# 1/sqrt(var + eps) on GpSimd: one power in place of a bit guess and two cubic steps

## What was changed

`root` on POOL becomes three instructions: a power with exponent -0.5, read from a tile that is set once, and the two that make -mean/sqrt(var + eps). It serves groups 2 to 4 and units 0 to 7. DVE makes the bit guess only where it also runs the cubic steps (groups 0 and 1, unit 8); elsewhere it only adds eps. The counts of the semaphores follow. Nothing else moves.

```diff
+        mhalf = sb1("mhalf", [P, 4])
...
-        ROOT0, ROOT = 11, 14
+        ROOT0, ROOT = 11, 3
...
             def root(rs, mv, lo, hi, n, done):
-
-                v, y, h, f, nm = (rs[:, c, lo:hi] for c in range(5))
-                n = [ROOT * n]
-
-                def then(ins):
-                    n[0] += 1
-                    ins.then_inc(done, 1)
-                    pool.wait_ge(done, n[0])
-
-                for _ in range(2):
-                    then(pool.tensor_tensor(h, y, y, ALU.mult))
-                    then(pool.tensor_tensor(h, h, v, ALU.mult))
-                    then(pool.tensor_scalar(f, h, 3 / 8, -10 / 8, ALU.mult, ALU.add))
-                    then(pool.tensor_tensor(f, f, h, ALU.mult))
-                    then(pool.tensor_scalar(f, f, 15 / 8, None, ALU.add))
-                    then(pool.tensor_tensor(y, y, f, ALU.mult))
-                then(pool.tensor_tensor(nm, mv[:, lo:hi, 0], y, ALU.mult))
-                then(pool.tensor_scalar(nm, nm, -1.0, None, ALU.mult))
+                v, y, nm = rs[:, 0, lo:hi], rs[:, 1, lo:hi], rs[:, 4, lo:hi]
+                pool.tensor_tensor(y, v, mhalf[:, 0:hi - lo], ALU.pow).then_inc(done, 1)
+                pool.wait_ge(done, ROOT * n + 1)
+                pool.tensor_tensor(nm, mv[:, lo:hi, 0], y, ALU.mult).then_inc(done, 1)
+                pool.wait_ge(done, ROOT * n + 2)
+                pool.tensor_scalar(nm, nm, -1.0, None, ALU.mult).then_inc(done, 1)
 
             def root_rows(n):
-                pool.wait_ge(guess1, 2 * (n + 1))
+                if n == 2:
+                    pool.memset(mhalf[:, :], -0.5).then_inc(half, 1)
+                    pool.wait_ge(half, 1)
+                pool.wait_ge(guess1, n + 3)
                 root(rs1, mv1, *GROUPS[n], n - 2, root1)
 
             def root_unit(p):
-                pool.wait_ge(guess2, 2 * (p + 1))
+                pool.wait_ge(guess2, p + 1)
                 root(rs2, mv2, *UNITS[p], p, root2)
...
-            def guess(rs, mv, lo, hi, n, done):
+            def add_eps(rs, mv, lo, hi, done):
                 dve.tensor_scalar(rs[:, 0, lo:hi], mv[:, lo:hi, 1], EPS, None, ALU.add).then_inc(done, 1)
-                dve.wait_ge(done, 2 * n + 1)
+
+            def first_guess(rs, lo, hi, n, done):
+                dve.wait_ge(done, n)
                 dve.tensor_scalar(rs[:, 1, lo:hi].bitcast(I32), rs[:, 0, lo:hi].bitcast(I32), -0.5,
                                   float(0x5F3759DF), ALU.mult, ALU.add).then_inc(done, 1)
...
-                guess(rs1, mv1, lo, hi, n, guess1)
+                add_eps(rs1, mv1, lo, hi, guess1)
+                if n < 2:
+                    first_guess(rs1, lo, hi, 2 * n + 1, guess1)
...
-                guess(rs2, mv2, lo, hi, p, guess2)
+                add_eps(rs2, mv2, lo, hi, guess2)
+                if p == LAST:
+                    first_guess(rs2, lo, hi, LAST + 1, guess2)
```

More of the change, by code:

```diff
@@ L199, in build @@
         ln1, ln2, guess1, guess2 = sem("ln1"), sem("ln2"), sem("guess1"), sem("guess2")
-        root0, root1, root2, root3 = sem("root0"), sem("root1"), sem("root2"), sem("root3")
+        root0, root1, root2, root3, half = sem("root0"), sem("root1"), sem("root2"), sem("root3"), sem("half")
         norm1, norm2, q_last = sem("norm1"), sem("norm2"), sem("q_last")
@@ L1355, in root_last @@
             def root_last():
-                dve.wait_ge(guess2, 2 * LAST + 2)
+                dve.wait_ge(guess2, LAST + 2)
                 root(rs2, mv2, B - 1, B, 0, root3)
```

## The program it belongs to

```
x = x + attention(layernorm(x), ctx, ctx)     # 32 query heads, 8 key/value heads, 8 wide
x = x + ffn(layernorm(x), gate_w, w1, w2, w3) # 8 experts, the best 2 of each row
layernorm(x) = (x - mean) / sqrt(var + 1e-5)
```

## Baseline

| | us |
|---|---|
| median of 3 runs | 445.28 |
| lowest and highest | 444.84, 445.86 |
| the profiled execution | 443.68 |
| its span | 441.8 |
| busy in the span: PE, DVE, ACT, POOL | 355.9, 233.6, 196.7, 183.6 |

### One profiled run, no edit

The page is one execution under the profiler, slowest core; times in us unless marked ns, Lnnn a source line. Parts: engine busy times, 40 slices in busy tenths (PEclk is TensorE's granted clock), DMA queues, the critical chain, the costliest instruction groups (busy, mean ns, idle before and its releaser), DMA issues.

```text
span 441.8 us, 8620 instructions
## 1 busy us (share of the span) xinstructions
PE 355.9 (81%) x2255; PEld 255.9 (58%) x2256; DVE 233.6 (53%) x659; ACT 196.7 (45%) x397; POOL 183.6 (42%) x361
## 2 busy tenths in 40 slices
PE   0177878798888879833059999999999999999991
PEld 0054444455445445222038888888888888888870
DVE  6777786888787776558943222233232222333320
ACT  3325768686777657859022223222222332322220
POOL 6662263377655746476301232322222332222232
PEclk9989999999999998975559999999999999999997
DMA  6676798968876785853412333333333333333222
GB/s 204 148 156 128 216 222 202 225 151 208 202 180 183 185 218 165 282 170 107 144 48 37 61 50 49 48 50 57 48 51 57 48 48 48 52 54 48 36 24 24
DMA packets 46209, 51.16 MB, mean 116 GB/s; under 512 B 18659, under 2 KB 39267, under 8 KB 46179
## 3 DMA queue, kind: packets, MB, share of 16 engines
q1 hardware_dynamic: 37299, 39.64, 35.3%
q0 software_dynamic: 7152, 9.34, 13.5%
q10 hardware_dynamic: 1728, 1.82, 1.3%
HBM read 31.51 MB, written 16.69 MB: 109 GB/s over the span
## 4 chain that ended last, share of the span: by engine, by line
PE 53%; DMA 16%; DVE 8%; issue 8%; POOL 8%; SPq 3%; ACT 2%; POOLq 1%; ACTq 0%
PE bank L898 25%; PE bank L916 15%; DMA qst<-negT 10%; PE bank L908 4%; DVE wlo L1306 3%; POOL slots_d L545 3%; DMA rows<-rows 2%; PE bank L886 2%; PE bank L720 2%; PE bank L697 1%; SPq L315 1%; DMA qst<-qparts_d 1%; PE bank L694 1%; POOL x L516 1%; PE bank L733 1%
## 5 line engine op out<-in xcount | busy, mean ns | idle before, releaser
L660 POOL DMA_INDIRECT out_rows<-ys,meta x39 | 60.9, 1561 | 155.6 <-DVE ys L1537 145.3
L1251 DVE TENSOR_REDUCE negm<-bank 128x4 f32<-128x512 f32 x128 | 83.9, 680 | 25.0 <-PE bank L697 23.5
L1530 DVE TENSOR_TENSOR gat<-bank,sil 128x512 f32<-128x512 f32 x39 | 27.0, 692 | 112.8 <-PE bank L898 112.8
L967 ACT ACTIVATE prob<-bank 128x512 f32<-128x512 f32 x128 | 73.1, 597 | 26.7 <-PE bank L720 23.6
L916 PE MATMUL bank<-w,gT 128*128 x312 | 73.9, 380 | 0.8 <-ACT gT L1171 0.8
L1165 ACT ACTIVATE sil<-bank 128x512 f32<-128x512 f32 x39 | 23.3, 597 | 105.9 <-PE bank L898 105.9
L720 PE MATMUL bank<-qst,kst 128*128 128x512 bf16 x128 | 49.0, 387 | 20.8 <-DMA qst<-negT 18.8
L898 PE MATMUL bank<-whi,xhi 128*128 x156 | 60.3, 468 | 1.2 <-ACT xhi L1159 1.2
L916 PEld LDWEIGHTS bank<-w,gT 128*128 128x128 f32 x312 | 56.3, 190 | 7.1 <-issue 1.0
L697 PEld LDWEIGHTS bank<-kst,qst 125*128 125x128 bf16 x512 | 41.5, 102 | 23.3 <-issue 2.8
L697 PE MATMUL bank<-kst,qst 125*128 125x128 bf16 x512 | 51.8, 227 | 0.0
(11 more groups left out here) (121 smaller groups left out, 474.5 us busy)
## 6 DMA issues: line engine op xcount, KB each, us to landing
xs<-slots_d SPq DMA_DIRECT2D x39, 129.0 KB, 2.0
w<-in_w1T SPq DMA_DIRECT2D x8, 512.0 KB
w<-in_w3T SPq DMA_DIRECT2D x8, 512.0 KB
w<-in_w2T SPq DMA_DIRECT2D x8, 512.0 KB
qparts_d<-qp SPq DMA_DIRECT2D x16, 192.0 KB, 4.9
qst<-qparts_d SPq DMA_DIRECT2D x16, 192.0 KB
qst<-qparts_d SPq DMA_DIRECT2D x16, 128.0 KB
vblk<-in_v SPq DMA_DIRECT2D x16, 128.0 KB
```

Of the source, the lines that this page charges most:

```text
L660: pool.indirect_dma_start(out, IndirectOffsetOnAxis(ap=meta[:, r4, 0:1].bitcast(I32), axis=0), ys[:, r4, :], None, compute_op=ALU.add).the ...
L967: act.activation(prob[:, k, :], ps_e[k % 2][:, :], ACT.Exp, scale=SCALE).then_inc(exp_done, 1)
L1251: dve.tensor_reduce(negm[:, b % 2, g * G:(g + 1) * G], ps_s[(8 * b + g) % 3][:, :].rearrange("p (h t) -> p h t", h=G), AX.X, ALU.max, nega ...
L1530: dve.tensor_tensor(gat[:, u, :], ps_h3[u][:, :], sil, ALU.mult).then_inc(g_done, 1)
```

## Timing with the edit

The kernel now needs 0.69% less time.

| | before | after |
|---|---|---|
| median of 16 runs each, us | 444.69 (441.68 to 449.35) | 441.17 (438.14 to 451.75) |
| ratio, 95% interval | | 0.9931 (0.9907 to 0.9955) |
| profiled execution, us | 443.68 | 440.44 |
| its span, us | 441.8 | 438.6 |
| its mean granted clock | 0.943 | 0.939 |

The change makes the kernel 3.1 us faster by the ratio (0.69% of 444.69; by the interval 2.0 to 4.1) and 3.5 us by the medians. Forecast were 3.8 us. The profiled pair differs by 3.2 us.

What follows compares the result with a forecast made beforehand. PE runs 39 expert tiles at a fixed pace, so only their start, 224.68 us, can move, through waits for POOL's roots. Tail 2.5 + packed stretch 1.3 = 3.8 us, from 445.28 to 441.5 us; 8 in 10 range 439.5 to 448.

Steps and rivals of the forecast that it cites:

- likeliest case: Whole kernel: 3.8 us gained, to 441.5 us, its own range 440 to 443; chance 0.50.
- Cost of an edit: POOL's roots: twelve of 14 instructions go (3.4 us), one power of duration p comes in; a root saves 3.3 - p.
- The tail: Unit 7's short root lets batch 15's sum start at 196.56 in place of 199.06, so PE's tiles start 2.5 us earlier.
- Token copy and wait: Tail on POOL: with power duration p, root, token copy and wait end at 196.2, before `att` at 196.52.
- The packed stretch: 86 to 107 us, POOL without a hole: first transposes 0.65 us earlier, second 1.7; three quarters, 1.3 us, gained.
- It moves along if it takes as long as before: Transfer of the transposed maxima, awaited 1.70 us at 115.54: starts with the transpose, so shifts with it if equally long.
- Roots that are worth nothing: Group 2, 3 and units 0, 2 to 6: hidden, nothing gained; at most under 3 us if a cover is gone.
- (a): Only one of the tail and packed stretch gains arrives: 2.3 us gained, 443.0 us; chance 0.15.
- (b): First power, at group 2, is delayed because its code isn't where GpSimd can run it: 444.4 us; chance 0.10.
- (c): Power's time grows steeply with its elements, 1.5 us each: 2.7 us slower, 448.0; decides from about 1 us; chance 0.20.
- (d): Nothing moves because the roots are hidden after all: 445.3 us; chance 0.05.

Runs made afterwards that it cites:

- e1: The changed kernel run again without an edit; ratio 0.9856 to the kernel before, median 444.41 us.
- e2: Kernel before with the power only in unit 7's root, the old root elsewhere on POOL; ratio 0.9947, median 444.13 us.
- e4: Changed kernel with row tiles of their own for batches 14 and 15, so the token copy waits for no one; ratio 0.9885 to the kernel before.
- e5_old_slots: Kernel before, without the power, with row tiles of their own for batches 14 and 15; ratio 0.9996, median 444.49 us.
- e11: Kernel before with twelve more multiplies (3.3 us) in each of two roots, unit 1 and group 4; ratio 1.0131, median 450.02 us.
- e3: Kernel before with the power in groups 2 to 4 and units 0 to 6, the old root for unit 7; ratio 0.9931, median 442.60 us.
- e6: Changed kernel with own tiles for batches 14 and 15 and batch 14's sum ahead of unit 5's scatters; ratio 0.9847 to the kernel before.
- e9: Changed kernel with scratch powers and multiplies of 1 to 32 elements; only profiled: a power takes about 1.6, 2.9, 5.4 us at 8, 16, 32.
- e12: The same kernel as e6 on another chip; ratio 0.9828 to the kernel before, median 440.61 us.
- e10: Kernel before, without the power, with own tiles for batches 14 and 15 and batch 14's sum ahead of unit 5's scatters; ratio 0.9975, median 442.42 us.
- e5_doubled: Kernel before with twelve more multiplies (3.3 us) in each of nine roots, groups 3 and 4 and units 0 to 6; ratio 1.0609, median 470.74 us.

## Afterwards

### Why the prediction was right, and where not

**The whole.** 3.1 us measured against 3.8 forecast, inside the likeliest case. But the split was wrong: both gains were forecast too high (2.5 us for 0.75, and 1.3 for 0.5, in the profiled pair), a third of 1.7 us was put at nothing, and that these errors made up for each other was luck.

**Cost of an edit: right in its form, low in its fixed part.** 0.4, 0.6 and 1.0 us were forecast for 1, 2 and 4 elements; 0.58, 0.73, 1.05 it is. The forecast had 0.2 us an element, from a guess of a hundred steps, on top of 0.2; the slope is 0.16, and 0.42 us stand ahead of it. DVE loses eleven guesses, not ten (659 instructions before, 648 after), of 0.15 us each.

**The tail: the failed step.** "Token copy and wait take it to 195.8 + p = 196.2. Then `att` is last." The wait was counted as if it cost nothing because it had cost nothing behind a long root. It is for a landing that comes 3.5 to 3.9 us after the last scatter leaves POOL (e1, e2, after), and this path is nearly as long as the old root was: 0.75 us of gain are left in the profiled pair, 1.1 in e2. With it taken away the step holds: 2.34 us (e4 against e5_old_slots) for 2.5. Nothing else of the tail was off: from the sum of batch 15 to the tiles it is 25.4 to 25.6 us in every kernel, and ACT's old wait of 2.53 us for the root is gone, but its normalization of batch 14 has the same wait for unit 5's scatters in the code, and starts with the token copy (timeline of ACT, after; the releaser is not named):

```profile
195.58 0.60 ACT L1023 ACTIVATE rows<-x,rs 128x256 f32<-128x256 f32 x1 [2.12 <-issue]
```

**The packed stretch: its bound is shown, its gain is smaller than forecast.** e11 shows POOL as its bound (5.8 of 6.6 us). Both waits of PE for `negp` went, as said, and POOL had the first split ready 0.95 us earlier (97.70 in place of 98.65) where 0.65 were forecast. But PE came late to it in this profile, by the 1.42 us that it stood at 95.56, and neither pair of transposes was earlier: +0.58 and +0.23, where the forecast had -0.65 and -1.7. What all profiles agree on is the time between the two: 7.84 to 7.88 us in the six others and the changed kernel with short roots (e1, e3, e4, e6, e9, e12), 8.08 to 8.65 with long ones (before, e2, e5_old_slots, e10), so 0.2 to 0.8 us, where the forecast had 1.05; at the second pair it is now DVE that PE waits for. The transfer behind it took 6.6 to 7.4 us from its issue to its first use in six profiles with short roots, 7.9 to 8.1 in three with long ones, but 8.4 in e9. "It moves along if it takes as long as before" was thus wrong on the good side in most of them. Unit 1's scatters are issued some 3 us earlier with short roots, which may keep them out of its way; that was not tried. At the end of the stretch, at the sum of batch 7, the profiled pair is 0.5 us apart, not 1.3.

**"Roots that are worth nothing": wrong for the units.** The roots of units 2 to 6 sit on a chain (root, ACT's rows, exponentials, PE) that e5_doubled shows to be tight against delay, and unit 4's scatters at 169.89 waited 0.91 us for a root, that of unit 5. With shorter roots those waits, 1.5 us on ACT in all, are gone. Unit 6's root and the scatters behind the row copy were judged rightly: the copy does hold them, longer than before (4.60 us against 2.21). What the units' roots are worth can be read between the sums of batches 7 and 13, behind the packed stretch, if profiles are compared that have the same time at half clock there. With 3.4 us of it, those with long roots take 57.33, 57.24 and 56.44 us (before, e5_old_slots, e11), those with short ones 55.65, 55.95 and 56.48 (after, e4, e9). With none it is 56.07 and 55.95 (e2, e10) against 54.01 (e6). By the averages that is 1 us with such a fall of the clock, 2 without one (from a single short profile), and 1.7 in the profiled pair, where the forecast had nothing, with under 3 us as its bound.

**What stays open.** Which of the waits there, ACT's or the transfers', gives back how much: differences between single profiles are as large as the effect, and ratios are good to 0.4%.

**The rivals.** (a) was half of the truth: both gains shrank, but a third came in, from the units' roots. (b) has no row for it: the first power takes 1.06 us, and the mean of that form is 1.05. The Trainium skill (GPSIMD Engine Reference, section 2.1, Instruction dispatch) puts a first call to a freshly loaded kernel at about 6 us; this trace doesn't show such a load for the power, which starts 0.08 us behind the instruction before it. (c) has the right form, since the time does grow with the width, but 0.16 us an element is far from the one at which it decides. (d) is excluded by the interval.

### What to carry to other kernels

When a stall is cut, list every wait between its end and the next consumer and compute when each would be released, above all buffer-reuse waits that the trace prints nothing for because they were covered: here a landing 3.9 us after its issue took the place of the root and left 0.75 us of 2.5. A path is tested from the side on which it can be lengthened (e5, e11): that shows which queue carries the delay on, though what a shortening gives back is less, and ends at the next wait. Once an engine's work is short, look again at what stands beside it: the tiles of their own shortened the piece between the last two sums by 0.2 us with the long root and by 1.8 with the short one. And an order is judged by what is queued behind it: the same move of a sum brought 1.2 us in the last step and cost more than that in six.

### What the hardware showed beyond that

- PE's granted clock. Between 45 and 190 us it is at the higher level (2.4 GHz), but in one to four places of each profile (six in e5_doubled) it falls to half (1.2 GHz). Most falls last 3.4 us; seven profiles have one of 6.8 us, as e3 does here from 134.6 on, and e9 has one of 10.2. Where PE is busy throughout, 3.4 us at half clock cost 1.7, an estimate. Each fall follows or falls into a wait of PE, mostly for the transposed maxima and mostly of about 2 us or more, though one in e4 has only waits of up to 1.14 us ahead of it, and not each such wait is followed by a fall. In e3 (timeline of PE) the wait ends at 134.14, and behind it the four score products take 0.59 us that took 0.38 at 131.06:

```profile
131.06 0.38 PE L711 MATMUL bank<-kst,qst 125*128 125x128 bf16 x4
```

```profile
134.14 0.39 PE L734 MATMUL bank<-qst,kst 128*128 128x512 bf16 x1 [2.25 <-DMA qst<-negT]
...
134.59 0.59 PE L711 MATMUL bank<-kst,qst 125*128 125x128 bf16 x4
```

The stretches of 5 us around it (PE's clock is the third number from the end):

```profile
125.00:130.00 5.00, 4.96 (x46) 2.69 (x46) 3.48 (x9) 3.15 (x9) 2.50 (x5) 1.00 0.94 207
...
135.00:140.00 5.00, 5.00 (x25) 2.63 (x24) 2.41 (x11) 1.36 (x3) 0.65 (x3) 0.50 0.63 141
```

- At the tail small operations of POOL are held up that aren't elsewhere. Behind unit 5's last scatter the token copy took 0.76 us and the multiply after it 0.75 in place of 0.20 and 0.19 in the kernel before; in the changed one the copy took 0.48, in place of 0.20 at 174.15, and the power 0.58. Behind the scatters of earlier units the copy takes 0.19 to 0.21 us. What holds them up was not looked for.
